# Graph attention hops: near rows gathered from a table of three bf16 parts, two near tiles in every group

## Chip, cores and metric

The kernel runs on one core of one Trainium2 chip. The metric is the device time of one execution in microseconds. TensorE is called PE (its weight loads PEld), VectorE DVE, ScalarE ACT, GpSimd POOL, SyncE SP, as in the profile. The processor that feeds PE, which computes addresses and waits for semaphores, is PE's sequencer (PEldq or PEq in the rows).

## What is computed

The input is a graph of 6250 nodes with 64 features and 200000 edges (source `head`, destination `tail`, one of 50 types). Two layers follow one another. The first, a relational attention in two hops, is the one that the change is about:

```
def agg(emb):
    a_input = jnp.concatenate([emb[head], emb[tail]], axis=-1)
    h = a_input @ fc_w.T + fc_b
    e = jnp.sum(h * rel_e, axis=-1)
    e = jnp.where(e > 0, e, LEAKY_SLOPE * e)
    m = jax.ops.segment_max(e, head, num_segments=N)
    ex = jnp.exp(e - m[head])
    denom = jax.ops.segment_sum(ex, head, num_segments=N)
    w = ex / denom[head]
    agg_emb = jax.ops.segment_sum(emb[tail] * w[:, None], head, num_segments=N)
    return agg_emb + emb
```

After each hop the rows are normalised. Then come a layer norm, a graph convolution whose weight is made by a GRU cell from large matrices, and another layer norm.

## The kernel before, in words

**Stages.** The first stage sorts the edges into tiles while the GRU's weights are read (to about 1066 us). A short stage prepares the hops. Each hop is one Block with a program for every engine; between the hops a Block normalises and builds the tables anew. Then the graph convolution runs to the end.

**Groups.** The edges are sorted by the block of their head (50 blocks of 125 nodes) and cut into groups of KT = 4 tiles of P = 128 edges, so 512 edges a group, 408 live groups in a hop. A round is UNROLL = 8 groups; `pipelined` writes eight groups out in the body of a hardware loop and runs the stages of different groups in one step: in step i PE does `sums` of group i-7, `scores` of i-2, `spread` of i-4, `turn_prob` of i-6 and `gather` of i-1, in this order.

**The tail rows.** Each edge needs the row of its tail: 64 features, a one, and R = 50 scores (TW = 115 columns). It is had in two ways. POOL reads it from DRAM with an indirect DMA, one for each tile (line 1525, `rows<-tab_d`). Or it is "near": the tile's tails lie in few blocks of the table `tab` in SBUF, and PE multiplies a one-hot matrix `hot_near`, made by DVE (line 1709), with those blocks (`gather`, line 1555). Even groups have two near tiles, one over GW = 2 blocks and one over GW_B = 3, and POOL gathers two tiles; odd groups have one near tile over two blocks, and POOL gathers three. `hot_near` and `tab` are f32.

**What PE's sequencer does in a gather.** Before it, an empty matmul on `zero_t` (line 1543) clears the bank. A hardware loop over the sweeps (here one pass) follows, with the wait for `near_rdy`. The blocks' numbers come from `pe_words`, one word for two groups, read into registers once a round (line 83): a shift and a mask give the number, and fused register instructions give the address of each matmul whose right side is `ds(at + b, 1)` or, in `scores` (line 1583), `a_split[:, ds(bb, 1), j, :]`.

**Waits.** `turn_prob` (line 1572) turns the exponentials, ACT copies them to `prob` (line 1619), and the next step's `sums` (line 1593) waits for `prob_rdy`, for POOL's rows (`landed`) and for `added`; a wait of line 38 is one of the helper `wait`. `gather` waits for `kept` (ACT has copied the last gather out, line 1639) and `near_rdy`. DVE and ACT each run one program of the same steps; SP loads `lo_wide` and `code_wide`, the rows from which the one-hot matrices are made, four groups ahead. The loop of rounds is line 112.

**Around the hops.** The stage before the hops gathers records of the near tiles on POOL (line 1101, six columns of 112 groups) and of all tiles (line 1105), and DVE makes the code rows and words from them. `finish` normalises after a hop (lines 1285 to 1295). The table for POOL is stored in DRAM at line 335. In the last stage line 1949 has a similar form: three matmuls for each address.

Of the kernel before, what the change touches and what calls it, by code (L numbers as in the profile page):

```python
# [5 lines left out]
ALU = mybir.AluOpType  # L6
# [14 lines left out]
KT = 4  # L21
# [57 lines left out]
def blocks_from(eng, table, i0, n, top, each):  # L79

    words = -(-n // each)
    at = i0 // each if isinstance(i0, int) else i0 >> (each // 2)
    _, v = eng.bass.values_load_multi_w_load_instructions(
        table[0:1, ds(at, words)], engines=(eng.engine,), min_val=0, max_val=2 ** 30 - 1,
        skip_runtime_bounds_check_because="a word holds four numbers of six bits")
# [16 lines left out]
def pipelined(eng, n, body, table=None, top=0, link=None, each=2):  # L102
# [22 lines left out]
def gnn_kernel(nc, x, src, dst, typ, relT, fc_w, fc_b, w_ih, w_hh, h_col, h_mat, b_ih, b_hh, out):  # L125
# [53 lines left out]
    NEAR_COLS = 6  # L179
# [3 lines left out]
    NBW = MAX_NEAR * GW_B  # L183
    FAR_REL = 90
# [10 lines left out]
    with ExitStack() as ctx:  # L195
# [45 lines left out]
        row_all = sb("row_all", [P, max(PLACES, LIST_COLS + 3 * NW)], I32)  # L241
# [5 lines left out]
        PIECES_BEFORE, IDX_BEFORE = PIECES // RING * 16, 3 * 16  # L247
# [93 lines left out]
        with ExitStack() as ph:  # L341
# [61 lines left out]
            tile_w = sb1("tile_w", [P, 5, CHUNKS + NEAR_COLS])  # L403
            tile_g = sb1("tile_g", [P, 3, CHUNKS + NEAR_COLS])
            tile_h = sb1("tile_h", [P, 3, CHUNKS + NEAR_COLS])
            tile_i = sb1("tile_i", [P, 3, CHUNKS + NEAR_COLS], I32)
# [55 lines left out]
            behind, behind_n = (sort_b.bitcast(F32)[:, j * SLOT_COLS * NB:(j + 1) * SLOT_COLS * NB]  # L462
                                .rearrange("p (c b) -> p c b", b=NB) for j in range(2))
            assert 2 * SLOT_COLS * NB <= SORT
# [183 lines left out]
            def _(dve):  # L648
# [269 lines left out]
                k_f, q_f, odd_f, is_a, is_b, is_r, low, tmp1 = (tile_c[:, j:j + 1] for j in range(8))  # L918
# [4 lines left out]
                link(dve.tensor_scalar(tile_k[:, 0:1], tile_k[:, 1:2], 1, None, ALU.bitwise_and))  # L923
                link(dve.tensor_copy(odd_f, tile_k[:, 0:1]))
                link.mark(dve.tensor_scalar(is_a, k_f, 0.0, None, ALU.is_equal))
                link.mark(dve.tensor_scalar(low, odd_f, -1.0, 1.0, ALU.mult, ALU.add))
                link.sync()
                link(dve.scalar_tensor_tensor(out=is_b, in0=k_f, scalar=1.0, in1=low, op0=ALU.is_equal, op1=ALU.mult))
                link(dve.tensor_tensor(is_r, is_a, is_b, ALU.add))
                link(dve.tensor_scalar(is_r, is_r, -1.0, 1.0, ALU.mult, ALU.add))  # L930
                link.mark(dve.tensor_tensor(low, is_b, is_r, ALU.subtract))
                link(dve.scalar_tensor_tensor(out=tmp1, in0=k_f, scalar=-2.0, in1=odd_f, op0=ALU.add, op1=ALU.add))
                link.mark(dve.tensor_tensor(tmp1, tmp1, is_r, ALU.mult))
                link(dve.scalar_tensor_tensor(out=k_f, in0=is_r, scalar=3.0, in1=is_a, op0=ALU.mult, op1=ALU.add))
                link(dve.tensor_scalar(is_a, is_a, -1.0, 1.0, ALU.mult, ALU.add))
                for j, v in enumerate((k_f, is_a, low, is_r, tmp1)):
                    link.mark(dve.tensor_copy(tile_w[:, j, 0:CHUNKS], v.broadcast_to([P, CHUNKS])))
                link.mark(dve.memset(tile_w[:, 0, CHUNKS:CHUNKS + 4], 1.0))
                link.mark(dve.memset(tile_w[:, 1:3, CHUNKS + 4:], 1.0))
# [3 lines left out]
                link(dve.tensor_scalar(group_no[:, CHUNKS + 4:], iota_f[:, 0:2], float(GN), part_f[:], ALU.mult, ALU.add))  # L943
                link.mark(dve.tensor_scalar(group_no[:, CHUNKS + 4:], group_no[:, CHUNKS + 4:], 2.0, None, ALU.mult))
# [11 lines left out]
                link(dve.tensor_tensor(tile_g[:, 2], tile_g[:, 2], tile_g[:, 1], ALU.add))  # L956
                link(dve.tensor_scalar(tile_h[:], tile_g[:], 1.0, None, ALU.add))
                link(dve.tensor_copy(tile_i[:], tile_h[:]))
                link(dve.tensor_scalar(tile_i[:], tile_i[:], 1, None, ALU.logical_shift_right))
                link(dve.tensor_copy(tile_h[:], tile_i[:]))  # L960
                link.mark(dve.tensor_tensor(tile_h[:, 0], tile_h[:, 0], tile_h[:, 1], ALU.subtract))
                link.mark(dve.tensor_tensor(tile_h[:, 2], tile_h[:, 2], tile_h[:, 1], ALU.subtract))
                link.mark(dve.tensor_tensor(tile_g[:, 0], tile_g[:, 0], tile_g[:, 1], ALU.subtract))
                link.mark(dve.tensor_tensor(tile_g[:, 2], tile_g[:, 2], tile_g[:, 1], ALU.subtract))
                link.sync()
                for v, j in ((tile_g[:, 0], 0), (tile_g[:, 2], 1), (tile_h[:, 0], 2), (tile_h[:, 2], 3)):
                    link.mark(dve.tensor_tensor(v, v, tile_w[:, j], ALU.mult))
                link.sync()
# [1124 lines left out]
```

## Time and profile before

| | |
|---|---|
| median of 3 runs | 5189.71 us (5189.45 to 5191.02) |
| the profiled execution | 5187.74 us |
| its span, first to last instruction | 5185.9 us |
| mean granted clock of TensorE | 0.899 |
| PE, PEld, DVE, ACT, POOL busy | 4116.0, 3327.7, 3702.4, 2328.1, 3224.1 us |
| both hops, first to last empty matmul | 1391 us each |

The profile is of one execution. Busy times are of the engine proper: register instructions, branches and semaphores of a sequencer don't count as busy, and idle time with no releaser in the profile is put down to "issue". PE's matmuls are pipelined, so its busy share isn't its use of the array. An f32 matmul shows as two records. In a line view the columns are: instruction and count, shortest/median/longest duration in ns, first and last start in us.

### The profile page before, as it was taken

What the parts mean: (1) busy time and instruction counts of PE and PEld (TensorE: products, weight loads), DVE (VectorE), ACT (ScalarE), POOL (GpSimd) and SP (SyncE); (2) the same over time, 40 slices, a digit from 0 to 9 for tenths busy, and PEclk for the clock granted to TensorE, in tenths of its full rate; (3) what the DMA queues carried; (4) which work ended last, traced back from release to release, by engine and by line L of the source; (5) the groups of instructions that cost most, each with busy time, mean ns of one, the idle gap of its engine ahead of it and who ended that gap; (6) DMA issues with size and microseconds to landing.
All of it is one profiled execution on the core that took longest, in us unless ns stands there. A gap on an engine that the chain in (4) does not pass through costs nothing. (4 is left out here: it accounts for less than half of the span.)

```text
span 5185.9 us, 194597 instructions
## 1 busy us (share of the span) xinstructions
PE 4116.0 (79%) x51067; PEld 3327.7 (64%) x51068; DVE 3702.4 (71%) x11149; ACT 2328.1 (45%) x5659; POOL 3224.1 (62%) x3241
## 2 busy tenths in 40 slices
PE   2666666629999999999759999999999478888874
PEld 0001111119999999999759999999999356666664
DVE  7988488647777777777767777777777545555555
ACT  6201000016666666666536666666666112222221
POOL 0055677637777777777447777777777067777774
PEclk7667888759999999999879999999999589899897
DMA  7999999936556666566356565665566133333332
GB/s 269 421 410 411 419 419 417 410 86 165 157 160 159 160 159 160 159 159 158 78 142 162 156 161 159 162 158 160 157 161 153 21 68 68 69 69 69 69 69 47
DMA packets 502232, 935.41 MB, mean 180 GB/s; under 512 B 153045, under 2 KB 301966, under 8 KB 452978
## 3 DMA queue, kind: packets, MB, share of 16 engines
q1 hardware_dynamic: 397729, 759.23, 45.5%
q0 software_dynamic: 103328, 174.55, 14.2%
q8 instruction: 59, 0.97, 0.1%
q10 hardware_dynamic: 1072, 0.31, 0.0%
q14 instruction: 44, 0.35, 0.0%
HBM read 917.50 MB, written 14.15 MB: 180 GB/s over the span
## 5 line engine op out<-in xcount | busy, mean ns | idle before, releaser
L1525 POOL DMA_INDIRECT rows<-tab_d,stage_idx x2040 | 1963.0, 962 | 922.7 <-issue 380.1
L1593 PE MATMUL ps_g<-rows,prob 128*128 128x65 f32 x6528 | 867.0, 276 | 188.8 <-issue 148.1
L1593 PEld LDWEIGHTS ps_g<-rows,prob 128*128 128x128 f32 x6528 | 795.7, 192 | 270.3 <-issue 270.3
L1908 POOL DMA_INDIRECT tab<-y_d,stage_src x768 | 732.6, 954 | 369.0 <-issue 174.9
L1619 ACT ACTIVATE prob<-ps_p 128x512 f32<-128x512 f32 x816 | 487.4, 597 | 873.9 <-PE ps_p L1572 774.7
L596 PE MATMUL ps_gate<-ring,h_sb 128*1 128x512 f32 x3072 | 551.7, 802 | 387.9 <-DMA ring<-w_ih 192.5
L1555 PE MATMUL ps_t<-tab,hot_near 128*128 x5712 | 834.0, 286 | 13.3 <-DVE hot_near L1709 11.5
L1555 PEld LDWEIGHTS ps_t<-tab,hot_near 128*128 128x128 f32 x5712 | 707.0, 193 | 23.3 <-issue 13.9
L1682 DVE CUSTOM_DVE_ANT_0 masked<-lower,ps_s,m_old 128x512 f32<-128x512 bf16 x816 | 609.8, 747 | 138.9 <-DVE x_sum L1673 99.1
L533 POOL DMA_INDIRECT rec_d<-arena,row_all x294 | 346.4, 1178 | 468.2 <-PE ps_gate L596 415.9
L2000 DVE TENSOR_SCALAR to_node<-wins_list,row_all 128x384 bf16<-128x384 bf16 x864 | 289.9, 340 | 461.8 <-PE ps_all L1949 439.6
L1643 ACT ACTIVATE lower<-arena,far_bias 128x512 bf16<-128x512 bf16 x816 | 582.8, 714 | 0.0
L1624 ACT ACTIVATE prob_t<-masked,m_new 128x512 f32<-128x512 f32 x816 | 581.3, 712 | 0.4 <-DVE m_new L1682 0.4
L2062 ACT ACTIVATE arena<-ps_all 128x384 bf16<-128x384 f32 x432 | 212.1, 491 | 803.9 <-PE ps_all L1936 799.4
L1709 DVE TENSOR_SCALAR hot_near<-arena,node_code 128x640 f32<-128x640 bf16 (+1 forms) x816 | 385.9, 473 | 250.0 <-issue 230.1
L1564 PE MATMUL ps_s<-ident_f,score 128*128 128x128 f32 x3264 | 515.3, 281 | 0.0
L596 PEld LDWEIGHTS ps_gate<-ring,h_sb 128*1 128x1 f32 x3072 | 41.3, 81 | 714.6 <-DMA ring<-w_ih 440.4
L1572 PE MATMUL ps_p<-ident_f,prob_t 128*128 128x128 f32 x3264 | 491.8, 273 | 0.0
L1949 PE MATMUL ps_all<-arena,to_node 128*128 128x64 bf16 x7776 | 458.6, 203 | 3.2
L1583 PE MATMUL ps_x<-a_split,hot_t 128*128 x9792 | 442.2, 184 | 0.4
L1949 PEld LDWEIGHTS ps_all<-arena,to_node 128*128 128x128 bf16 x7776 | 375.5, 102 | 90.2 <-issue 11.5
L1580 PE MATMUL ps_x<-far_type,hot_t 128*128 128x50 bf16 x3264 | 402.4, 185 | 0.0
(477 smaller groups left out, 6535.6 us busy)
## 6 DMA issues: line engine op xcount, KB each, us to landing
arena<-lo_d SPq DMA_DIRECT2D x816, 256.0 KB
ring<-w_ih SPq DMA_DIRECT2D x192, 1024.0 KB
ring<-w_hh SPq DMA_DIRECT2D x192, 1024.0 KB
arena<-code_d SPq DMA_DIRECT2D x408, 160.0 KB
rows<-tab_d,stage_idx POOLq DMA_INDIRECT x2040
arena<-list_lo_d SPq DMA_DIRECT2D x216, 128.0 KB
arena<-code_d SPq DMA_DIRECT2D x408, 64.0 KB
tab<-y_d,stage_src POOLq DMA_INDIRECT x768
```

Source lines behind the costliest of these rows:

```text
L596: mm = pe.matmul(ps_gate[32 * j:32 * j + 1, r % 2, :], lhsT=h_sb[:, pc:pc + 1], rhs=ring[:, n % RING, j, :], start=(pc == 0), stop=(pc == ...
L1525: pool.indirect_dma_start(out=rows[:, h * 4 + g, k, :], out_offset=None, in_=tab_d[hop], in_offset=bass.IndirectOffsetOnAxis(ap=stage_idx[ ...
L1555: mm = pe.matmul(ps_t[:, k * TW:(k + 1) * TW], lhsT=hot_near[:, p, at0 + b, :], rhs=tab[:, ds(at + b, 1), 0:TW].rearrange("p a c -> p (a c)"),
L1564: mm = pe.transpose(ps_s[:, p, k * P:(k + 1) * P], score[:, p, k:k + 1].broadcast_to([P, P]), ident_f[:])
L1572: mm = pe.transpose(ps_p[:, k * P:(k + 1) * P], prob_t[:, p, k * P:(k + 1) * P], ident_f[:])
L1593: mm = pe.matmul(ps_g[:, p, 0:C + 1], lhsT=prob[:, p, k * P:(k + 1) * P], rhs=rows[:, u, k, 0:C + 1], start=(k == 0), stop=(k == KT - 1))
L1619: act.activation(prob[:, q, :], ps_p[:], ACT.Copy).then_inc(prob_rdy, 1)
L1624: act.activation(prob_t[:, q, :], masked[:, q, :], ACT.Exp, bias=m_new[:, q:q + 1], scale=-1.0)
L1643: act.activation(lower[:, (u - 1) % 4, :].rearrange("p (k e) -> p k e", k=KT), lo_wide[:, (u - 1) % 8].rearrange("p (k s e) -> p k s e", k ...
L1682: dve.tensor_tensor_reduce(masked[:, p, :], lower[:, (u - 5) % 4, :], ps_s[:, p, :], 1.0, m_old[:, p:p + 1], ALU.add, ALU.min, m_new[:, p: ...
L1908: pool.indirect_dma_start(out=rows[:, g, k].rearrange("p j c -> p (j c)"), out_offset=None, in_=y_d, in_offset=bass.IndirectOffsetOnAxis(a ...
L1949: mm = pe.matmul(ps_total[:, ds(slots[j % KT] + k, 1), :].rearrange("p a c -> p (a c)"), lhsT=to_node[:, j % 4, k * P:(k + 1) * P], rhs=go ...
```

## The change

- A second table `tab_bf` of bf16 holds each row as three parts whose sum is the f32 value, and `gather` multiplies each block's three parts one after the other into the same sum. `hot_near` is bf16.
- Every group has two near tiles, over two and three blocks; POOL gathers the two others in every group. A word of `pe_words` belongs to one group. The table has 51 blocks rather than 75; the late tile's first block is set to 0 where a sweep would begin behind the table.
- `Parts` makes the parts: ACT casts, POOL subtracts, twelve casts and eight subtractions for each hop, in the Blocks before the hops.
- The working buffers of a hop lie in `tab`, which is free then. `finish` of the first hop starts from `x0`; that of the second adds the three parts up.
- In the stage before the hops there are eight near columns rather than six, and fewer small operations to place the tiles.

Not shown: those placing operations, the code rows of the late tile for all groups, and the new places of buffers in the last stage.

```diff
-    at = i0 // each if isinstance(i0, int) else i0 >> (each // 2)
+    at = i0 if each == 1 else i0 // each if isinstance(i0, int) else i0 >> (each // 2)
...
-def pipelined(eng, n, body, table=None, top=0, link=None, each=2):
+def pipelined(eng, n, body, table=None, top=0, link=None, each=1):
...
-    NEAR_COLS = 6
+    NEAR_COLS = 8
+    NEAR = 2
     HEAD = (2 * GE, (GW + GW_B) * P)
     TW = C + 1 + R
     MAX_NEAR = -(-NB // GW)
     NBW = MAX_NEAR * GW_B
+    NBT = -(-NB // GW_B) * GW_B
+    OVER = 64 - (NBT - GW_B + 1)
+    assert 0 <= OVER and NBW - GW_B + OVER < 128
...
-                self.project = Project(ph, hop, tab, p12, P, 2 * R, rows_rdy, turned, ps)
+                self.project = Project(ph, hop, tab, p12, C + 1, 2 * R, rows_rdy, turned, ps)
...
+        tab_all = sb("tab_all", [P, NBT * 3 * TW + NBT * 3 * TW % 2], BF16)
+        tab_bf = tab_all[:, 0:NBT * 3 * TW].rearrange("p (b j w) -> p b j w", b=NBT, j=3)
...
-        pe_words, act_words = (row_all[0:1, LC * P + j * NW:LC * P + (j + 1) * NW] for j in range(2))
+        act_words, pe_words = row_all[0:1, LC * P:LC * P + NW], first_b[0:1, 0:NG + 8]
...
+        class Parts:
+
+
+            CASTS = ((0, 0), (1, 0), (0, 1), (1, 1), (0, 2), (1, 2), (2, 0), (3, 0), (2, 1), (3, 1), (2, 2), (3, 2))
+            RESTS = ((0, 0), (1, 0), (0, 1), (1, 1), (2, 0), (3, 0), (2, 1), (3, 1))
+
+            part_rdy, rest_rdy = fc_ld, piece_ld[RING - 1]
+
+            def __init__(self, hop, scores, ready=None):
+                self.scores, self.ready = scores, ready
+                self.parts_before = FC_BEFORE + hop * len(self.CASTS)
+                self.rests_before = PIECES_BEFORE + hop * len(self.RESTS)
+
+            def whole(self, unit):
+                lo, hi = halves[unit % 2]
+                return tab[:, lo:hi, 0:C] if unit < 2 else self.scores(lo, hi)
+
+            def part(self, unit, j):
+                lo, hi = halves[unit % 2]
+                return tab_bf[:, lo:hi, j, 0:C] if unit < 2 else tab_bf[:, lo:hi, j, SC:SC + R]
+
+            def rest(self, unit):
+                lo, hi = halves[unit % 2]
+                w = C if unit < 2 else R
+                at = NB * W + lo * C
+                return tab[:].rearrange("p b w -> p (b w)")[:, at:at + (hi - lo) * w].rearrange("p (b w) -> p b w", w=w)
+
+            def cast(self, act, n):
+                unit, j = self.CASTS[n]
+                if j == 0:
+                    if self.ready:
+                        self.ready(act, unit)
+                    src = self.whole(unit)
+                else:
+                    act.wait_ge(self.rest_rdy, self.rests_before + self.RESTS.index((unit, j - 1)) + 1)
+                    src = self.rest(unit)
+                act.activation(self.part(unit, j), src, ACT.Copy).then_inc(self.part_rdy, 1)
+
+            def pool(self, pool):
+                for unit, j in self.RESTS:
+                    pool.wait_ge(self.part_rdy, self.parts_before + self.CASTS.index((unit, j)) + 1)
+                    pool.tensor_tensor(self.rest(unit), self.rest(unit) if j else self.whole(unit), self.part(unit, j),
+                                       ALU.subtract).then_inc(self.rest_rdy, 1)
...
-                        (pe_words, 2, (behind(group_first, 1, 2), behind(group_block, 2, 2), behind(group_first, 0, 2),
-                                       behind(group_block, 1, 2), first_b[0:1, :])),
+                        (pe_words, 1, (behind(group_first, 1, 1), behind(group_block, 2, 1), behind(first_b, 1, 1))),
...
+            if old is None:
+                step(dve.tensor_tensor(emb, tab_bf[:, lo:hi, 0, 0:C], tab_bf[:, lo:hi, 1, 0:C], ALU.add))
+                step(dve.tensor_tensor(emb, emb, tab_bf[:, lo:hi, 2, 0:C], ALU.add))
+            step(dve.tensor_tensor(emb, emb if old is None else old[:, lo:hi], sq, ALU.add))
...
+                                parts.pool(pool)
...
-                                tables.scalar(act, {3: lambda: norm_root(act, 2, *halves[1])})
+                                tables.scalar(act, {3: lambda: norm_root(act, 2, *halves[1]), 5: lambda: parts.cast(act, 0),
+                                                    **{8 + n: lambda n=n: parts.cast(act, 1 + n) for n in range(5)}})
+                                for n in range(6, len(parts.CASTS)):
+                                    parts.cast(act, n)
...
+                in_tab = tab[:].rearrange("p b w -> p (b w)")
+                rows = in_tab[:, 0:8 * KT * W].rearrange("p (u k w) -> p u k w", u=8, k=KT)
+                at = 8 * KT * W
+                masked, prob_t, prob = (in_tab[:, at + j * 2 * GE:at + (j + 1) * 2 * GE].rearrange("p (i e) -> p i e", i=2)
+                                        for j in range(3))
+                at += 6 * GE
...
+                lower = in_tab[:, at:at + 2 * GE].bitcast(BF16).rearrange("p (i e) -> p i e", i=4)
+                at += 2 * GE
+                hot_near = in_tab[:, at:at + (GW + GW_B) * P].bitcast(BF16).rearrange("p (i b e) -> p i b e", i=2, b=GW + GW_B)
+                assert at + (GW + GW_B) * P <= NBW * W
...
-                                for k in range(near_tiles(g), KT):
+                                for k in range(NEAR, KT):
                                     if k == KT - 1:
                                         wait_tick(pool, tick, p_turned, g0 + g - 6)
-                                    elif k > near_tiles(g):
-                                        wait_tick(pool, tick, x_rdy, g0 + g - 2)
...
-                                parts = [(0, 0, GW, first + w * GW)]
-                                if near_tiles(u) == 2:
-                                    parts.append((1, GW, GW_B, first_late + w * GW_B))
+                                tiles = [(0, 0, GW, first + w * GW)]
+                                late = pe.snap(first_late + w * GW_B)
+                                tiles.append((1, GW, GW_B, late * (1 - ((late + OVER) >> 6))))
                                 pe.wait_ge(near_rdy, sweeps * g + (w + 1))
-                                for k, at0, width, at in parts:
+                                for k, at0, width, at in tiles:
                                     at = pe.snap(pe.bass.s_assert_within(
-                                        at, 0, NBW - width, skip_runtime_bounds_check_because=
+                                        at, 0, NBT - width, skip_runtime_bounds_check_because=
                                         "the first block is held so low that the last sweep ends in the table"))
                                     for b in range(width):
-                                        mm = pe.matmul(ps_t[:, k * TW:(k + 1) * TW], lhsT=hot_near[:, p, at0 + b, :],
-                                                       rhs=tab[:, ds(at + b, 1), 0:TW].rearrange("p a c -> p (a c)"),
-                                                       start=False, stop=(b == width - 1), skip_group_check=True)
+                                        for j in range(3):
+                                            mm = pe.matmul(ps_t[:, k * TW:(k + 1) * TW], lhsT=hot_near[:, p, at0 + b, :],
+                                                           rhs=tab_bf[:, ds(at + b, 1), j, :].rearrange("p a c -> p (a c)"),
+                                                           start=False, stop=(j == 2), skip_group_check=True)
...
-                                gather(i - 1, (u - 1) % 8, (u - 1) % 2, number(0), number(2) if near_tiles(u - 1) == 2 else None)
+                                gather(i - 1, (u - 1) % 8, (u - 1) % 2, number(0), number(2))
...
-                                n = near_tiles(v)
+                                n = NEAR
...
-                                    n = near_width(u)
+                                    n = GW + GW_B
```

## Rows read from the trace of the kernel before

**Rows 1.** Page, part 1: busy time, share and instructions of each engine.
```profile
PE 4116.0 (79%) x51067; PEld 3327.7 (64%) x51068; DVE 3702.4 (71%) x11149; ACT 2328.1 (45%) x5659; POOL 3224.1 (62%) x3241
```

**Rows 2.** Windows, both hops: length; PE, PEld, DVE, ACT, POOL busy; clock; DMA share, GB/s.
```profile
1140.00:2530.00 1390.00, 1294.93 (x16217) 1250.24 (x16218) 1090.15 (x3650) 950.13 (x2423) 982.19 (x1020) 1.00 0.62 159
...
2637.00:4027.00 1390.00, 1294.22 (x16207) 1249.69 (x16208) 1091.04 (x3647) 950.14 (x2423) 980.81 (x1020) 0.99 0.61 159
```

**Rows 3.** Line view of L1543, first hop; one per group of 512 edges.
```profile
L1543 PE MATMUL ps_t<-zero_t x408: 163/167/179, 1139.0 to 2530.2; 128*128 128x1 bf16 x136
```

**Rows 4.** Timeline of PE, three groups at 2005 us.
```profile
2004.71 0.17 PE L1543 MATMUL ps_t<-zero_t 128*128 128x1 bf16 x1
...
2005.61 1.08 PE L1593 MATMUL ps_g<-rows,prob 128*128 128x65 f32 x8 [0.19 <-issue]
...
2007.84 0.17 PE L1543 MATMUL ps_t<-zero_t 128*128 128x1 bf16 x1
...
2010.01 1.08 PE L1593 MATMUL ps_g<-rows,prob 128*128 128x65 f32 x8 [0.80 <-issue]
...
2012.24 0.17 PE L1543 MATMUL ps_t<-zero_t 128*128 128x1 bf16 x1
```

**Rows 5.** Timeline of all engines, the two groups before.
```profile
2001.33 0.17 PE L1543 MATMUL ps_t<-zero_t 128*128 128x1 bf16 x1
...
2002.45 0.97 PEld L1593 LDWEIGHTS ps_g<-rows,prob 128*128 128x128 f32 x8
...
2004.61 0.10 PEld L1543 LDWEIGHTS ps_t<-zero_t 128*128 128x128 bf16 x1
...
2004.91 0.60 ACT L1619 ACTIVATE prob<-ps_p 128x512 f32<-128x512 f32 x1 [0.98 <-PE ps_p L1572]
...
2005.58 0.97 PEld L1593 LDWEIGHTS ps_g<-rows,prob 128*128 128x128 f32 x8 [0.34 <-issue]
```

**Rows 6.** Line views, whole run: PE's sequencer (PEldq) works addresses out.
```profile
L1555 PEldq FUSED_REGOPS  x2856: 60/65/153, 1144.7 to 4027.7; - x191
...
L1583 PEldq FUSED_REGOPS  x2448: 46/46/51, 1146.2 to 4029.7; - x189
```

**Rows 7.** Line views, 2000.5 to 2002.4 us: sequencer at a gather of two tiles.
```profile
L1555 PEldq FUSED_REGOPS  x5: 60/65/135, 2000.9 to 2001.8; - x5
...
L1555 PEldq ALU_OP  x4: 36/36/36, 2000.7 to 2001.3; - x4
...
L38 PEldq EVENT_SEMAPHORE  x2: 51/51/51, 2002.2 to 2002.4; - x2
```

**Rows 8.** Line views, 2004.7 to 2010 us: wait for prob, next gather, round's end.
```profile
L38 PEldq EVENT_SEMAPHORE  x1: 753/753/753, 2004.8 to 2004.8; - x1
...
L1555 PEldq ALU_OP  x4: 36/36/36, 2007.2 to 2007.8; - x4
...
L38 PEldq EVENT_SEMAPHORE  x1: 51/51/51, 2009.9 to 2009.9; - x1
```

**Rows 9.** Line views of two lines with several addresses in a row.
```profile
L1583 PEldq FUSED_REGOPS  x3: 46/46/46, 2006.1 to 2006.3; - x3
...
L1583 PEldq ALU_OP  x2: 36/36/36, 2005.9 to 2006.0; - x2
...
L1949 PEldq FUSED_REGOPS  x3: 51/55/55, 4300.3 to 4300.6; - x3
```

**Rows 10.** Line views: loads of table words into PE's registers, four and eight.
```profile
L83 PEldq TENSOR_LOAD <-row_all x104: 328/332/348, 1138.6 to 4025.1; - x104
...
L1924 PEldq TENSOR_LOAD <-window x24: 587/592/602, 4154.0 to 5092.4; - x24
```

**Rows 11.** Groups by line: work of the kinds that lie around the hops.
```profile
L1101 POOL DMA_INDIRECT arena<-rec_d,tile_at x6 | 5.6, 933 | 1.7 <-issue 1.7
...
L1289 DVE TENSOR_TENSOR tab<-tab,acc 128x1536 f32<-128x1536 f32 (+1 forms) x4 | 7.3, 1825 | 0.1
...
L1099 POOL MEMSET tab<- 128x3200 f32 x1 | 2.8, 2764 | 50.0 <-POOLq L341 50.0
```

More of the change, by code:

```diff
@@ L81, in blocks_from @@
     words = -(-n // each)
-    at = i0 // each if isinstance(i0, int) else i0 >> (each // 2)
+    at = i0 if each == 1 else i0 // each if isinstance(i0, int) else i0 >> (each // 2)
     _, v = eng.bass.values_load_multi_w_load_instructions(
         table[0:1, ds(at, words)], engines=(eng.engine,), min_val=0, max_val=2 ** 30 - 1,
-        skip_runtime_bounds_check_because="a word holds four numbers of six bits")
+        skip_runtime_bounds_check_because="a word holds at most five numbers of six bits")
     def number(u, field):
@@ L917, in _ @@
                 link(dve.tensor_scalar(tile_k[:, 1:2], part_i[:], 2, None, ALU.logical_shift_right))
-                k_f, q_f, odd_f, is_a, is_b, is_r, low, tmp1 = (tile_c[:, j:j + 1] for j in range(8))
+                k_f, q_f, by_group, by_count, extra = (tile_c[:, j:j + 1] for j in range(5))
                 link.mark(dve.tensor_copy(k_f, tile_k[:, 0:1]))
@@ L922, in _ @@
                 link.sync()
[L923 to L936, printed above, removed]
+                link.mark(dve.tensor_scalar(by_group, k_f, float(NEAR), 1.0, ALU.is_ge, ALU.add))
+                link(dve.tensor_scalar(by_count, k_f, float(NEAR), None, ALU.min))
+                link(dve.tensor_tensor(extra, k_f, by_count, ALU.subtract))
+                for j, v in enumerate((by_group, by_count, extra)):
                     link.mark(dve.tensor_copy(tile_w[:, j, 0:CHUNKS], v.broadcast_to([P, CHUNKS])))
-                link.mark(dve.memset(tile_w[:, 0, CHUNKS:CHUNKS + 4], 1.0))
-                link.mark(dve.memset(tile_w[:, 1:3, CHUNKS + 4:], 1.0))
+                link.mark(dve.memset(tile_w[:, 0, CHUNKS:], 1.0))
+                link.mark(dve.memset(tile_w[:, 1, CHUNKS + 4:], 1.0))
                 group_no = tile_g[:, 0]
@@ L1272, in _ @@
                 act.activation(dis[:], dis[:], ACT.Sqrt).then_inc(sq_rdy, 1)
+                for n in range(len(parts.CASTS)):
+                    parts.cast(act, n)
                 act.wait_ge(s_rdy, 1)
@@ L1278, in gnn_kernel, with finish @@
         norm_sq, norm_rdy = sem("norm_sq"), sem("norm_rdy")
-        halves = ((0, half_cut), (half_cut, NB))
-        def finish(dve, step, n, lo, hi):
+        def finish(dve, step, n, lo, hi, old=None):
             def wide(v):
@@ L1316, in gnn_kernel, with made @@
                         tables = Tables(st, hop, rows_rdy)
+                        def made(act, unit):
+                            if unit < 2:
+                                act.wait_ge(rows_rdy, unit + 1)
+                            else:
+                                act.wait_ge(tables.project.taken, len(cuts4) // 2 if unit == 2 else len(cuts4))
+                        parts = Parts(hop, lambda lo, hi: tables.a_all[:, lo:hi, R:2 * R], made)
                         def sbl1(name, shape, dt=F32):
@@ L1429, in gnn_kernel @@
                 hot_t = sbh("hot_t", [P, 2, KT, 2, P], BF16)
-                hot_near = sbh("hot_near", [P, 2, GW + GW_B, P])
-                lower = sbh("lower", [P, 4, GE], BF16)
                 x_sum = sbh("x_sum", [P, KT, R])
```

94 lines of the change are left out of this document (39 added, 55 removed).

## The prediction, made blind

> **What bounds the kernel now.** The page comes first: PE is busy for 79% of the span and no other engine for more than 71% [rows 1]. The windows then show that the two hops are two thirds of the time, 1390 us of steady work each, with PE busy for 93% of it, the clock fully granted, and DVE, ACT and POOL busy for 1090, 950 and 982 us [rows 2]. There are 408 groups in a hop, and the empty matmul that opens a gather stands once in each: 1139.0 to 2530.2 us, so 1391.2 us for 407 steps, 3.42 us a group, 27.35 us for a round of eight [rows 3]. The sum below goes by the groups, so their kinds have to be told apart.
>
> The timeline of PE gives three of them, from one empty matmul to the next: 3.13 us (2004.71 to 2007.84), 4.40 us (2007.84 to 2012.24), and before them 3.38 us (2001.33 to 2004.71) [rows 4, 5]. Three things bound them.
> - After a gather of one tile (two blocks) PE stands still: its sequencer waits 753 ns from 2004.8 us [rows 8], until the probabilities' copy on ACT, 4.91 to 5.51, is done, and the sums' weights load at 5.58 [rows 5]. That is a loop from PE's turn over ACT's copy to PE's sums, and it doesn't get shorter with a shorter gather. From the empty load at 4.61 to 5.58 there are 0.97 us in which a gather is free.
> - After a gather of two tiles (five blocks) the array itself is late, by 3.38 less 3.13 = 0.25 us.
> - At the end of a round neither holds. The array waits 0.80 us for "issue" [rows 4]. This is PE's sequencer, the processor that computes addresses, waits for semaphores and hands matmuls to the array. Its rows are to be read as a third engine. It starts a two-tile gather at 2000.7 and is past the wait before the sums at 2002.25: 1.55 us [rows 7]. From the release of that wait, 2004.8 + 0.75 = 2005.55, it needs until 2007.2 to be at the next gather: 1.65 us [rows 8]. At the round's end it needs from 2007.2 to 2009.95, which is 2.75 us, thus 1.2 us over the 1.55 [rows 8]. The three make 1.65 + 1.55 + 1.2 = 4.40 us, exactly the slow group of [rows 4]. So the sequencer is already the bound once in eight groups, and in the others it has 3.38 - 3.20 = 0.18 us to spare.
>
> **The change, part by part.** *The near gather on PE.* Per pair of groups 7 f32 matmuls go and 30 bf16 ones come, 15 in each group. Every matmul whose table block is a register needs its address worked out by one fused register instruction, and an address serves again only if block and part are the same. This can be counted: line 1555 has 2856 of them, 816 groups by 3.5 blocks, and line 1583, where a block has three parts, has 2448, 816 by 3 [rows 6]. The parts of a block don't share one. So the new gather has 15 addresses where the long one had 5.
>
> The price of one more address: in the scores, two ALU steps and two more addresses lie between 2005.9 and 2006.3, 0.10 us a step; in the last stage the three addresses of a tile lie from 4300.3 to 4300.6, 0.15 us a step with three matmuls between [rows 9]; in the old gather six steps take 0.9 us (2000.9 to 2001.8), 0.15 us, with longer instructions of 60 to 135 ns [rows 7]. The added ones are of the 46 ns kind of line 1583, so I take 0.12 us, between 0.10 and 0.15. Ten of them: 1.2 us. Folding the late tile's first block back to zero adds a sum, a shift, a difference and a product of two registers. No row shows that chain; the shift is an ALU step of 0.1 us, the rest another fused instruction of the first-in-a-tile kind, 0.2 us, together 0.3 us, at least 0.1 and at most 0.5. One shift goes, as a word now belongs to one group: -0.1 us.
>
> Sequencer in a gather: 1.55 + 1.2 + 0.3 - 0.1 = 2.95 us. With the 1.65 us from the sums to the gather a group takes **4.60 us**, and both older bounds (3.13 and 3.38 us) are covered by it. At the round's end 1.2 us come on top, and eight words are loaded instead of four: 592 ns for eight against 332 for four [rows 10], +0.26 us. A round takes 8 x 4.60 + 1.2 + 0.26 = 38.26 us. A hop: 407 / 8 x 38.26 = 1946.5 us, less 1391.2 = +555.3. Two hops: **+1111 us**.
>
> *The array.* No row shows a bf16 matmul of 115 columns here; the 50 column ones stand closer than the f32 ones, which take 1.12 us for ten records (2001.33 to 2002.45) [rows 5], 0.11 us each. So 15 lie below 1.65 us, less than the 2.95 us in which they are handed over: nothing, in either direction. The Trainium skill, "TensorE: Matmul & The Clock Gate", section "Back-to-back issue gap", gives columns / 2.4 + 2.5 ns, an estimate of 50 ns each and 0.76 us for fifteen. By that rule alone the gather would fit in the free 0.97 us and the change would win; it is the first rival.
>
> *POOL, DVE, SP.* POOL gathers 4 tiles a pair, not 5; it was busy 982 of 1390 us and isn't the bound [rows 2]: nothing. DVE writes hot_near as bf16, always for five blocks: at 1090 / 408 = 2.7 us a group before, it is hidden by 4.60 us. ACT at 2.3 us likewise; a two-tile copy in every group is 0.1 us of that slack. SP's wider code rows come at a DMA share of 0.62 [rows 2], which the longer groups lower. If the sequencer were no cover, ACT's loop (3.13 us) still would be.
>
> *Around the hops.* Before them: two more record gathers on POOL in front of PE's turns, 0.93 us + 0.3 us idle each [rows 11], 2.5 us; wider small operations on DVE, some 4 us. The twelve casts on ACT and eight subtractions on POOL have no row; a POOL memset writes 3200 elements in 2.76 us [rows 11], so a subtraction of 1600 takes from 1.4 us up, say to 4: 11 to 32 us in all. Before the first hop POOL is idle for longer than that behind its gathers, and between the hops during the store of the table. Both cover them, though ACT's casts can delay the tables' second half: +4 us (0 to 20). At the end, the embedding is put together again from three parts, four DVE operations of 1.83 us [rows 11]: +7.3 us, on the path. Together **+17 us**.
>
> Sum: the profiled execution's own time 5187.74 + 1111 + 17 = 6316 us; the median of the runs shown is 2 us above that execution, so **6318 us**.
>
> **The rivals.**
> - *Faster, by the array.* If the sequencer gets through 15 addresses while the array is busy with older work, the gather fits in the 0.97 us; every group is bound by ACT's loop at 3.13 us, the round's end at 4.40 + 0.26. A round is 7 x 3.13 + 4.66 = 26.57 us, a hop 1351.7, so 2 x -39.5 + 17 = -62: 5128 us. It decides if the sequencer needs less than 3.13 - 1.65 = 1.48 us for the new gather, less than the old one's 1.55. Against it: the round's end, where 1.65 + 1.55 + 1.2 fits to 0.01 us; the steps lie in series. Chance 0.04.
> - *The parts share an address* (the compiler puts the part's offset into the matmul). Sequencer: 1.65 + 1.55 + 0.3 - 0.1 = 3.40 us; round 28.66 us; hop 1458: +134 + 17, 5341 us. Against it stand the 2448 of [rows 6]. Chance 0.05.
> - *The clock falls.* The array would idle much of each group. From the sums at 2005.61 to the empty matmul at 2007.84 are 2.23 us of array work [rows 4]; at 1.2 GHz, the lower of the two levels, 4.46 us. The gather, below 1.65 us now, say half of that, takes 1.6 us then: 6.06 us a group. A round is 8 x 6.06 + 1.46 = 49.9 us, a hop 2540, 2 x 1149 + 17: 7503 us. Against it: the 0.80 us pause of each round leaves the granted clock at 1.00 [rows 2], and the new pauses are shorter. Chance 0.04.
>
> **How the numbers follow.** My forecast has 0.87. Its range: addresses at 0.10 or 0.15 us are -0.2 or +0.3 us a group, the folding -0.2 or +0.2; taken together as independent, -0.28 and +0.36 us by 814 groups, -230 and +293 us: 6090 to 6610. Outside lie the rivals (0.13) and the worst corners of the forecast, two in ten in all. A change under 0.2% (10 us) can't be told from none here. Only the first rival is faster, 0.04; "same" needs a price between two rivals, 0.01; slower 0.95.
>
> **What would show it.** Right: empty matmuls 4.6 us apart and 6.1 at the round's end; 15 fused register instructions per gather at the matmul line; the array's idle time before the new gather's matmuls, put down to "issue"; ACT's and DVE's waits longer, nothing waiting for POOL; granted clock near 1. The address price is wrong if the gather's matmuls stand other than 0.12 us apart. The whole is wrong if the groups stand at 3.1 us (array or ACT's loop bound), if the fused instructions number five per gather, or if the granted clock in a hop is well under 1.

## The result, and the profile after

The changed kernel takes 6451.9 us (median of 4 runs, 6442.04 to 6460.53) against 5189.58 us before: a ratio of 1.2432, 95% interval 1.2411 to 1.2454. The forecast was 6318 us, between 6090 and 6610. It is slower, by the mechanism forecast, and 134 us more than its likeliest value.

The profile shows the busy line of its page, then the windows of both hops and the empty matmul's line in each (columns as in [rows 1 to 3]). The profiled execution took 6453.63 us, its span is 6451.8 us.

```profile
PE 4996.4 (77%) x57596; PEld 3903.0 (60%) x57598; DVE 3693.0 (57%) x11129; ACT 2474.6 (38%) x5683; POOL 2846.6 (44%) x2853
```
```profile
1170.00:3160.00 1990.00, 1730.71 (x19445) 1536.87 (x19445) 1066.39 (x3646) 1006.59 (x2423) 770.24 (x813) 0.90 0.43 114
3285.00:5280.00 1995.00, 1718.27 (x19451) 1522.92 (x19451) 1065.73 (x3649) 1007.69 (x2423) 769.46 (x813) 0.91 0.43 114
```
```profile
L1581 PE MATMUL ps_t<-zero_t x408: 163/167/211, 1164.9 to 3163.0; 128*128 128x1 bf16 x136
...
L1581 PE MATMUL ps_t<-zero_t x408: 163/167/211, 3279.5 to 5283.8; 128*128 128x1 bf16 x136
```

The hops take 1998.1 and 2004.3 us, where they took 1391.2 each: +1220.0 of the 1265.9 us between the two profiled executions. DVE and ACT do about the work of before and POOL 212 us less a hop, in 1.44 times the time [rows 2]. PE, which by its busy share was the bound, is now busy for 87% of a hop instead of 93%. The granted clock in the hops fell from 1.00 and 0.99 to 0.90 and 0.91, which the forecast had not. The sum by place, forecast beside it: hops +1220 (+1111); before the first hop +25.9 (+10.5), between the hops +9.9 (0), behind them +10.1 (+7.3).

**An ordinary group.** PE's timeline from the sums of one group to those of the next:

```profile
2001.31 1.08 PE L1632 MATMUL ps_g<-tab 128*128 128x65 f32 x8
...
2003.10 0.60 PE L1611 MATMUL ps_p<-ident_f,tab 128*128 128x128 f32 x4
2003.54 0.17 PE L1581 MATMUL ps_t<-zero_t 128*128 128x1 bf16 x1
2003.56 0.48 PE L1594 MATMUL ps_t<-tab_all,tab 128*128 x6
2004.43 1.28 PE L1594 MATMUL ps_t<-tab_all,tab 128*128 x9 [0.39 <-issue]
2005.90 0.29 PE L1632 MATMUL ps_g<-tab 128*128 128x65 f32 x1 [0.18 <-issue]
```

From sums to sums are 4.59 us. The array is done with the older work at 2003.70, takes the six matmuls of the new gather that are ready, and then waits twice, 0.39 and 0.18 us, each time for "issue". Nine matmuls take 1.28 us from the first's start to the last's end; the last starts 8 steps after the first, and with one matmul's 0.22 us taken off that is 0.13 us a step. A step that long isn't the array's pace: below, sixteen of 256 columns stand 0.109 us apart. The sequencer's rows of the same gather, and of the whole run:

```profile
L1594 PEldq FUSED_REGOPS  x16: 46/48/135, 2002.9 to 2005.4; - x16
...
L1594 PEldq ALU_OP  x3: 32/36/36, 2002.8 to 2003.9; - x3
L1594 PEldq MOVE  x1: 29/29/29, 2004.2 to 2004.2; - x1
```
```profile
L1594 PEldq FUSED_REGOPS  x13056: 46/48/153, 1170.0 to 5285.0; - x198
```

Fifteen addresses and one instruction of the fold, 16 by 816 = 13056, where there were 2856 [rows 6]. The gather occupies the sequencer from 2002.8 to the wait before the sums at 2005.85, 3.0 us (forecast 2.95).

**A round's end.** PE's timeline, then its weight loads:

```profile
1978.62 1.29 PE L1594 MATMUL ps_t<-tab_all,tab 128*128 x9 [0.47 <-issue]
1981.51 1.94 PE L1632 MATMUL ps_g<-tab 128*128 128x65 f32 x8 [1.60 <-issue]
...
1983.94 1.09 PE L1603 MATMUL ps_s<-ident_f,score 128*128 128x128 f32 x4
1984.83 1.06 PE L1611 MATMUL ps_p<-ident_f,tab 128*128 128x128 f32 x4
1985.68 0.21 PE L1581 MATMUL ps_t<-zero_t 128*128 128x1 bf16 x1
```
```profile
1981.48 1.78 PEld L1632 LDWEIGHTS ps_g<-tab 128*128 128x128 f32 x8 [1.70 <-issue]
```

In the 1.6 us gap the sequencer closes the loop of sweeps, jumps to the head of the loop of rounds and loads eight words:

```profile
L112 PEldq COMPARE_BRANCH  x1: 230/230/230, 1980.1 to 1980.1; - x1
...
L83 PEldq TENSOR_LOAD <-first_b x1: 594/594/594, 1980.5 to 1980.5; - x1
```

That much was forecast. What follows wasn't: the sums take 1.94 us instead of 1.08, the transposes of `spread` (line 1603) and `turn_prob` (line 1611) 1.09 and 1.06 instead of 0.63 and 0.60. The windows of this kernel say why (clock third from the end):

```profile
1974.00:1979.70 5.70, 4.99 (x57) 4.16 (x56) 3.25 (x11) 3.24 (x9) 2.78 (x3) 1.00 0.18 36
...
1981.50:1984.50 3.00, 2.99 (x27) 3.00 (x28) 0.61 (x3) 0.00 (x0) 0.26 (x1) 0.50 0.92 215
```

At the end of the pause the granted clock falls from 1.00 to 0.50, which is the lower of the two levels (1.2 of 2.4 GHz), and the step from empty matmul to empty matmul is 8.06 us (1977.62 to 1985.68) instead of the 6.06 forecast. The sequencer runs ahead meanwhile, so the next step is shorter (3.9 us in the median). Over the rounds the median at the end is 7.34 us in the first hop and 8.02 in the second. Taken together, the two steps are 11.5 and 11.6 us in the mean, for a forecast of 6.06 + 4.60 = 10.66, so a round loses 0.9 to 1.0 us there, and not the 2 us that the one step shows.

This happened at 98 of the 102 round's ends of the two hops. The trace has 66 more falls of the clock within the rounds, behind pauses of about 0.4 us. They cost next to nothing: in the five middle steps of a round the sequencer goes from one wait of line 1580 to the next in 4.57 to 4.65 us in the mean, falls included. In the old kernel, with its 0.80 us pause [rows 4], the clock didn't fall once in the hops.

### The profile page after: what moved, and what is told of

Same layout as the page of the kernel before. It is cut to its first block and busy times, and to the rows that moved or that the text cites. A ratio compares the mean times of both kernels' runs of the same rounds, so it can differ in the third digit from the quotient of the medians.

```text
span 6451.8 us, 217688 instructions
## 1 busy us (share of the span) xinstructions
PE 4996.4 (77%) x57596; PEld 3903.0 (60%) x57598; DVE 3693.0 (57%) x11129; ACT 2474.6 (38%) x5683; POOL 2846.6 (44%) x2853
## 5 line engine op out<-in xcount | busy, mean ns | idle before, releaser
L1563 POOL DMA_INDIRECT tab<-tab_d,stage_idx x1632 | 1545.7, 947 | 2513.6 <-PE ps_g L1632 1926.0
L1594 PE MATMUL ps_t<-tab_all,tab 128*128 x12240 | 1400.4, 233 | 278.7 <-issue 267.6
L1594 PEld LDWEIGHTS ps_t<-tab_all,tab 128*128 128x128 bf16 x12240 | 1022.3, 105 | 581.1 <-issue 365.7
L1632 PE MATMUL ps_g<-tab 128*128 128x65 f32 x6528 | 955.7, 293 | 272.8 <-issue 226.7
L1658 ACT ACTIVATE tab<-ps_p 128x512 f32<-128x512 f32 x816 | 487.4, 597 | 1633.7 <-PE ps_p L1611 1559.4
L1632 PEld LDWEIGHTS ps_g<-tab 128*128 128x128 f32 x6528 | 862.9, 206 | 358.9 <-issue 356.0
L1721 DVE CUSTOM_DVE_ANT_0 tab<-tab,ps_s,m_old 128x512 f32<-128x512 bf16 x816 | 609.5, 747 | 264.1 <-PE ps_s L1603 124.6
L1682 ACT ACTIVATE tab<-arena,far_bias 128x512 bf16<-128x512 bf16 x816 | 581.4, 713 | 0.0
L1663 ACT ACTIVATE tab<-tab,m_new 128x512 f32<-128x512 f32 x816 | 581.2, 712 | 0.1
L1611 PE MATMUL ps_p<-ident_f,tab 128*128 128x128 f32 x3264 | 565.4, 302 | 0.0
```

Source lines behind the costliest of these rows:

```text
L1563: pool.indirect_dma_start(out=rows[:, h * 4 + g, k, :], out_offset=None, in_=tab_d[hop], in_offset=bass.IndirectOffsetOnAxis(ap=stage_idx[ ...
L1594: mm = pe.matmul(ps_t[:, k * TW:(k + 1) * TW], lhsT=hot_near[:, p, at0 + b, :], rhs=tab_bf[:, ds(at + b, 1), j, :].rearrange("p a c -> p ( ...
L1611: mm = pe.transpose(ps_p[:, k * P:(k + 1) * P], prob_t[:, p, k * P:(k + 1) * P], ident_f[:])
L1632: mm = pe.matmul(ps_g[:, p, 0:C + 1], lhsT=prob[:, p, k * P:(k + 1) * P], rhs=rows[:, u, k, 0:C + 1], start=(k == 0), stop=(k == KT - 1))
L1658: act.activation(prob[:, q, :], ps_p[:], ACT.Copy).then_inc(prob_rdy, 1)
L1663: act.activation(prob_t[:, q, :], masked[:, q, :], ACT.Exp, bias=m_new[:, q:q + 1], scale=-1.0)
```

## The experiments

Times of the kernel before beside these runs: 5187.27 us for the first four, 5186.62 for the next two, 5182.58 for the last three. "Groups" are steps between empty matmuls, medians. The edits are against the changed kernel, where nothing else is said.

**1. One address for the three parts.** All fifteen matmuls stay; parts 2 and 3 of a block are not read, and their share is left out of the sums.

```diff
-    rhs=tab_bf[:, ds(at + b, 1), j, :]
+    rhs=tab_bf[:, ds(at + b, 1), 0, :]
```

> The changed kernel, but all three matmuls of a block read the first part, so that one address serves the three; the parts that are left out are missing in the sums, and the number and size of the matmuls stay. Sequencer theory: ten of fifteen addresses go, 10 x 0.12 us of the 4.6 us of a group, so 3.4 us a group, a round of 28.7 us, and 5370 us in all (up to 5470 if the clock falls at the round's end as it does in the changed kernel). Array theory (fifteen bf16 matmuls and weight loads are what takes the time): nothing changes, 6450 us. Five fused register instructions per gather are to be seen in place of fifteen.

Measured: 5378.33 us (5369.66 to 5381.33), ratio 1.0364 (1.0347 to 1.0382). The compiler reuses the address, and the sequencer's row shows six instructions a gather (4896 = 816 x 6), five addresses and the fold:

```profile
L1594 PEldq FUSED_REGOPS  x4896: 60/72/152, 1169.7 to 4214.5; - x196
```

Groups fell to 3.26 to 3.34 us, hops to 1461.9 and 1462.6. With every matmul, column and weight load still there, 1074 us of the change's 1262 are gone. So most of the loss lies in the addresses.

**2. Parts 2 and 3 of 16 columns only.** Array work goes, addresses stay. What those two parts have beyond 16 columns is left out of the sums.

```diff
-    mm = pe.matmul(ps_t[:, k * TW:(k + 1) * TW], ..., rhs=tab_bf[:, ds(at + b, 1), j, :], ...)
+    n = TW if j == 0 else 16
+    mm = pe.matmul(ps_t[:, k * TW:k * TW + n], ..., rhs=tab_bf[:, ds(at + b, 1), j, 0:n], ...)
```

> The changed kernel, but the second and third part's matmuls are 16 columns wide rather than 115, so most of those parts is left out; fifteen addresses stay. Sequencer theory: groups stay at 4.6 us and the whole at 6450 us within 30 us. Array theory: 1725 columns a group become 735, so the gather should shorten by about half and the whole fall by some hundreds of us. If the clock is what counts, fewer columns could lower the granted clock and make it slower.

Measured: 6598.38 us in one run, 146 us *more* than the changed kernel. If the array at its full clock were the bound it would have won; the third branch of the expectation came true. The windows show the clock:

```profile
1180.00:3230.00 2050.00, 1807.45 (x19368) 1665.79 (x19368) 1074.83 (x3635) 986.70 (x2417) 767.23 (x805) 0.77 0.42 110
```

With shorter matmuls at the same sequencer pace the clock is at 0.77 in the hop, for 0.90. A short fall within a round changes little: at 1990.83 to 1995.37 us the array runs without a pause, with the clock at 0.62, and the sequencer still takes 4.6 us from one gather to the next (line 1580, 1992.1 to 1996.7). Behind a round's end the clock now stays low for longer:

```profile
2015.70:2025.70 10.00, 9.59 (x81) 9.36 (x82) 3.70 (x13) 2.39 (x6) 2.84 (x3) 0.50 0.68 166
```

Here the array is nearly always busy, and the step of the sequencer that starts at 2017.8 takes 5.7 us, because its waits now last until the array is done. The steps between empty matmuls lie mostly between 3.5 and 6.1 us. That the clock accounts for the whole of the 146 us wasn't tested by itself, with a filler beside the narrow matmuls.

**3. Without the fold.** (Here one sweep is enough, so the fold never acts.)

```diff
-    late = pe.snap(first_late + w * GW_B)
-    tiles.append((1, GW, GW_B, late * (1 - ((late + OVER) >> 6))))
+    tiles.append((1, GW, GW_B, first_late + w * GW_B))
```

> The changed kernel without setting the late tile's first block back to 0 (with one sweep, as here, it never does that). Sequencer theory: one register move and one fused instruction go, 0.24 us of each group by the changed kernel's trace, so 4.35 us a group and 6450 - 195 = 6255 us (6200 to 6330). Array theory: no change.

Measured: 6255.0 us in one run, 197 us less, or 0.24 us a group (197 / 814); groups 4.34 to 4.38 us. The fold costs 0.24 us, not 0.3, as the groups' medians say too (4.36 for 4.60). This is 3% of the kernel for a product that here always is the number itself.

**4. The pause at the round's end filled.** Sixteen matmuls of zeros, into columns of a bank that nobody reads, after the last gather of a round.

```diff
+    if u == 7:
+        wait(pe, added, i - 7)
+        for _ in range(16):
+            pe.matmul(ps_g[:, 1, 128:384], lhsT=zero_t[:], rhs=wins_list[:, 0:256],
+                      start=False, stop=True, skip_group_check=True)
```

> The changed kernel with sixteen extra matmuls of zeros (256 columns, fixed addresses, into an unused part of ps_g) behind the last gather of each round, which keep the array busy while the sequencer works on the round's end. Clock theory (a pause of 1.7 us there is followed by half the clock, and the step takes 7.3 to 8.1 us in place of 6.1): the granted clock in a hop rises from 0.90 to near 1, the step falls to 6.1 to 6.5 us, and the whole by 100 to 180 us to about 6300 us. Rival (the long step is sequencer work alone, or instruction fetch): the same time, or up to 40 us more.

Measured: 6388.36 us (6385.98 to 6390.41), ratio 1.2319 (1.2298 to 1.2339): work added, 63.5 us won. PE's timeline at a round's end:

```profile
2009.70 1.91 PE L1650 MATMUL ps_g<-wins_list,zero_t 128*128 128x256 bf16 x16
2011.45 1.03 PE L1632 MATMUL ps_g<-tab 128*128 128x65 f32 x8
...
2012.72 0.63 PE L1603 MATMUL ps_s<-ident_f,score 128*128 128x128 f32 x4
```

The transposes take 0.63 us again, the round's end 6.23 us, and the clock in the hops is 0.95. The direction was right, but the gain is less than half of what I expected (63.5 for about 150 us) and outside the 100 to 180 us that I gave. No fall follows a round's end any more. Within the rounds there are still 91 in both hops, although no pause there is longer than 0.55 us; here is one of them, with PE busy throughout:

```profile
1234.65:1237.95 3.30, 3.30 (x26) 3.07 (x26) 2.15 (x9) 1.58 (x5) 1.78 (x2) 0.50 0.12 30
```

The steps' medians in a round add up to 38.6 us, against 38.26 forecast. Of these 0.34 us some 0.1 lie in the step before the round's end, which is as much longer than the others in runs without a filler (4.43 and 4.46 for 4.36 us in experiment 3, 3.42 and 3.49 for 3.30 in experiment 1). The rest, some 0.25 us, I put down to the filler's own work (6.23 for 6.06 at the round's end, 4.72 for 4.60 behind it); this is an estimate. So the clock cost 63.5 us and some 25 us (0.25 by 102 rounds) that the filler's price hides, and not the 150 us expected.

**5. The new distribution in the old table.** Two near tiles in every group and two gathers of POOL, but f32 rows, f32 matmuls and no parts. The lines are against the kernel before.

```diff
+    NEAR = 2
...
-                def near_tiles(u):
-
-                    return 2 - u % 2
...
-def pipelined(eng, n, body, table=None, top=0, link=None, each=2):
+def pipelined(eng, n, body, table=None, top=0, link=None, each=1):
```

> Half of the change alone: the kernel before with two near tiles in every group (over two and three blocks, words and code rows for each group, POOL gathers two tiles), but the f32 table, f32 one-hot matrices and f32 matmuls, and nothing of the parts. If PE bounds the hops, every group costs what a two-tile group cost, 3.38 us, and the round's end 4.40 + 0.26: a round of 28.3 us for 27.3, so about +100 us, 5290 us. If POOL's gathers had a share in the time before, it is faster than before. Of the 1262 us that the whole change costs, the parts then carry over 1100.

Measured: 5282.21 us (5280.15 to 5285.15), ratio 1.0190 (1.0173 to 1.0207). Every group is a long one of the kernel before, 3.38 us, with hops of 1437.8 and 1436.5 us:

```profile
L1507 PE MATMUL ps_t<-zero_t x408: 163/167/167, 1148.5 to 2586.3; 128*128 128x1 bf16 x136
```

So the relief of POOL brings nothing, and more near work on PE costs 96 us. The first hop starts 9.5 us later than before (1139.0), a share of the setup that isn't the parts'; between the hops lie 98.9 us, 7.7 less than in the kernel before.

**6. POOL's subtractions replaced by memsets.** Parts 2 and 3 are then zero and their share of the sums is left out; the hops' program is unchanged.

```diff
-    pool.tensor_tensor(self.rest(unit), self.rest(unit) if j else self.whole(unit), self.part(unit, j),
-                       ALU.subtract).then_inc(self.rest_rdy, 1)
+    pool.memset(self.rest(unit), 0.0).then_inc(self.rest_rdy, 1)
```

> The changed kernel with POOL's subtractions replaced by memsets to zero, so the second and third part are zero. Port theory (a POOL subtraction that reads two operands keeps DVE's table operations waiting, 2.8 to 7.3 us where 0.7 us are needed): the 1024-element operations of the stage before the hops come back to 0.7 us, and the first empty matmul from 1164.9 to about 1147 us; between the hops some 5 us less; 6430 us in all. Rival (the delay is the wider work itself and two more record gathers): no more than 3 us.

Measured: 6418.23 us in one run, 35 us less than the profiled execution of the changed kernel. The first empty matmul stands at 1150.5 us, not 1164.9, and 100.7 us lie between the hops, not 116.5: 14.4 and 15.8 us less, where I expected 18 and 5. DVE's timeline before the first hop in the changed kernel, with POOL's, and then the same DVE instruction of this run (its line number is one lower from there on):

```profile
1105.76 7.25 DVE L1179 TENSOR_SCALAR arena<-arena 112x1024 int32<-112x1024 int32 x1
1112.93 0.68 DVE L1180 TENSOR_SCALAR arena<-arena 112x1024 int32<-112x1024 int32 x1
...
1118.43 2.95 DVE L1185 TENSOR_SCALAR arena<-arena 112x1024 int32<-112x1024 int32 x1
```
```profile
1100.07 12.38 POOL L1056 TENSOR_TENSOR tab<-tab,tab_all 128x1536 f32<-128x1536 f32 x4
1115.28 11.34 POOL L1056 TENSOR_TENSOR tab<-tab,tab_all 128x1200 f32<-128x1200 f32 x4 [2.82 <-ACT tab_all L1051]
```
```profile
1102.80 0.92 DVE L1178 TENSOR_SCALAR arena<-arena 112x1024 int32<-112x1024 int32 x1
```

While POOL subtracts, a DVE instruction that takes 0.92 us in this run lasts 7.25, ending 0.6 us after POOL's four do (1100.07 + 12.38 = 1112.45). In the gap until 1115.28 DVE runs at its own pace, then it is held again. Beside POOL's memsets the later ones, 2.76 to 2.95 us above, still take 1.28 to 1.63 us. The Trainium skill, "SBUF — State Buffer", section "SBUF: two separate sides", says that DVE (with two SBUF inputs or in a mode that uses both its ports) and GpSimd share a pair of ports under an exclusive lock, the loser waiting for the whole instruction. By these rows the trace agrees that DVE waits, and shows more: 7.25 us is longer than one subtraction (12.38 / 4 = 3.1 us).

**7. One address and no fold.** Experiments 1 and 3 together; parts 2 and 3 are left out of the sums.

> The changed kernel with all three matmuls of a block on part 0 (five addresses a gather) and without the fold of the late tile's first block; parts 2 and 3 are left out of the sums. Sequencer theory: 1.65 + 1.55 - 0.1 = 3.10 us a group, so for the first time the sequencer lies under ACT's loop (3.13 us): groups at 3.13 us, round end about 4.6 us, a hop near 1350 to 1370 us, in all about 5150 to 5190 us, thus no slower than the kernel before, with the same 30 bf16 matmuls and three-part table work as the changed kernel. If the array or the fifteen matmuls themselves cost something that the one-address run hid, groups stay at 3.26 us or more and the time at 5300 us or above.

Measured: 5221.76 us (5219.23 to 5224.27), ratio 1.0074 (1.0058 to 1.0091). The group's step was hit, five of eight at 3.12 us and a sixth at 3.2. The total is 32 us over my upper value. I had the round's end at 4.6 us; it is 4.79 and 4.93 us in the mean, the following steps 3.44 and 3.58, because now and then the clock falls there. The hops are 1379.4 and 1392.1 us, together 11 us shorter than before (1391.2 each), and around them lie 44 us more (24 before, 12.5 between, 7 behind). Fifteen matmuls that the array finds ready take this long:

```profile
2003.36 0.93 PE L1593 MATMUL ps_t<-tab_all,tab 128*128 x15
```

With one matmul's 0.21 us taken off, that is 0.72 us for 14 steps, 0.051 us each, weight loads included. In the hops the array part of the change is free once the sequencer is quick enough.

**8. No fold, and filled.** Experiments 3 and 4 together, one run.

> The changed kernel without the fold and with the 16 filler matmuls at the round's end. If the two terms are independent: no_fold took 197 us off, the filler 63.5 us, together 6452 - 197 - 64 = 6191 us, groups 4.36 us, round end 6.0 us. If the fold's share and the clock's share are the same time seen twice (a shorter round end already keeps the clock up), the time stays at 6225 us or above.

Measured: 6190.21 us, groups 4.34 to 4.38, round's end 5.99 and 5.95 us, hops 1871.2 and 1872.3. The terms add up, and this is the run with a full clock:

```profile
1180.00:3060.00 1880.00, 1724.72 (x20301) 1489.33 (x20299) 1074.29 (x3662) 1022.27 (x2444) 762.56 (x808) 1.00 0.46 120
```

**9. A filler in every group,** six matmuls after each of the other seven gathers of a round, and sixteen at its end.

```diff
-    if u == 7:
+    if stages[7] or u == 7:
...
-        for _ in range(16):
-            pe.matmul(ps_g[:, 1, 128:384], ...
+        for _ in range(16 if u == 7 else 6):
+            pe.matmul(ps_g[:, u % 2, 128:384], ...
```

> As the filler run, and six filler matmuls (0.65 us of array work) after every other gather as well. If falls of the clock within the round still cost time, they go: granted clock near 1.00 in a hop and under 6360 us. If the filler run had already brought back what the clock cost, the clock rises but the time doesn't fall: each group pays for one more wait and six more matmuls in the sequencer, from 6400 up to 6800 us (0 to 0.5 us a group).

Measured: 6697.78 us in one run, with the clock at 1.00 in the hop (0.95 with the filler at the round's end alone):

```profile
1180.00:3280.00 2100.00, 1911.78 (x22225) 1648.39 (x22223) 1057.84 (x3624) 1008.59 (x2411) 757.17 (x803) 1.00 0.41 107
```

Groups take 5.07 us. The second branch holds: a full clock within the round gives nothing back that pays for six more matmuls and a wait, 0.47 us a group. This fits the sequencer's steps in the changed kernel, which the falls within a round leave as they are: the time between groups is the sequencer's at either level, as long as the array at half clock still keeps up.

Not tried: one matmul of 345 columns over the three parts of a block, which would need five addresses with the exact sum. Its three products would stand side by side, so it would need three times the columns of `ps_t` and an addition behind it.

## Why the prediction was right, and where it was off

- **The sequencer as the bound**: right. Experiments 1 and 7 take addresses away (7 the fold too) and nothing of the array's work, and the groups go from 4.60 to 3.3 and 3.12 us, where ACT's loop (3.13) takes over, as worked out from [rows 4, 5].
- **Fifteen addresses at 0.12 us**: right. 13056 fused instructions; the gather takes 3.0 us in the sequencer (2.95), a group 4.55 to 4.62 us (4.60). The ten addresses cost (4.60 - 3.30) / 10 = 0.13 us each. That the group came out at 4.60 to the hundredth is partly luck: 0.1 us more for the addresses stand against 0.06 less for the fold.
- **The fold, 0.3 us**: 0.24, experiment 3. **Eight words, +0.26**: right, the load takes 594 ns.
- **POOL, DVE, SP, ACT hidden**: right. Experiment 5 shows that two gathers rather than three give POOL time and the kernel none.
- **The array's sum**: "15 lie below 1.65 us" held: 0.93 us from the first's start to the last's end (experiment 7). The page's rule that stands beside it in the prediction, columns / 2.4 + 2.5 ns in the Trainium skill, "TensorE: Matmul & The Clock Gate", section "Back-to-back issue gap", agrees: 50 ns by the rule, 0.051 us measured. What it leaves out is the sequencer. The rival by the array fell with the result itself; experiment 7 shows it with a quicker sequencer, 3.12 us a group. That of a shared address fell by the count of 13056; experiment 1 made it by hand: 5378 us, for 5341 forecast.
- **The clock**: the term that was mis-sized, +109 us over the forecast in the hops. I set it against the 0.80 us pause of before and wrote that "the new pauses are shorter". At the round's end this is false. There 1.2 + 0.26 = 1.46 us of sequencer follow straight on the last matmul handed over, and the array, which in the old kernel was still at older work, has nothing left: my own terms gave a pause of 1.5 us, and it is 1.6 in the median. Within the round it is true (0.39 us), and yet the clock fell there too, 66 times, which I had ruled out; only the cost was nothing, since the sequencer was the bound. So this rival came true in part, and cost at the round's end. Filled, the pause gives 63.5 us back (experiment 4), and the filler's own price hides some 25 more. Another 12 us or so are the step before the round's end, 0.1 us longer in every run; I found no reason for it. The 8 us or so that are left of the 109 stay open.
- **Around the hops**: the step "both cover them" failed, +46 us for +17 (my terms add up to 17.8). I priced POOL's subtractions by a memset's row [rows 11], counted them as hidden in POOL's idle time, and didn't ask whom a POOL instruction with two inputs keeps waiting. A subtraction is 3.0 us in the median, within my 1.4 to 4 (one took 5.1), and POOL had the time; DVE didn't. Of the 25.9 before the first hop 14.4 go with the subtractions (experiment 6) and 9.5 come with the distribution alone (experiment 5). Between the hops the stage is 15.8 us shorter without them, 5.9 us less than in the kernel before. That figure is rough, as the same stage took 116.0 to 123.0 us in the runs that leave it as it is. Behind the hops it is 10.1, where 7.3 were forecast for the four additions.

## What to carry to other kernels

Count the register-addressed operands of an inner step before splitting one operand into several: here each distinct address cost 0.13 us of PE's sequencer, more than a matmul of 256 columns with a fixed one (0.109 us), and fifteen in place of five cost 1074 us in a kernel of 5190, although the array had room for all of them (0.051 us each). Where PE's idle time says "issue", read the sequencer's own instructions as a further engine, and look for what ends up behind a loop's end, since a pause there may also cost the clock. Work put on POOL while DVE is on the path isn't hidden just because POOL is idle.

## What the runs showed of the hardware

- The granted clock fell to half behind 98 of the 102 pauses of 1.6 us at the round's ends, and behind none of 0.80 us in the kernel before. The pause alone doesn't decide: at nearly the same one it fell 67 times of 102 in experiment 3 (1.6 us, groups of 4.36 us) and 39 times in experiment 1 (1.5 us, groups of 3.30 us), and with no pause over 0.55 us it still fell 91 times in experiment 4. The Trainium skill, "TensorE: Matmul & The Clock Gate", Part 1, tells of a gate with a full and a half rate that follows the engine's activity; the levels agree, 1.00 and 0.50.
- Less work on the array made the kernel slower: 2/3 of the gather's matmuls cut from 115 to 16 columns, 0.77 clock, +146 us. Useless matmuls made it faster: -63.5 us.
- Sixteen matmuls of 256 columns with a fixed address and weights loaded anew stand 0.109 us apart (1.91 us less one of 0.27, over 15 steps), against 0.13 us for 115 columns with an address in a register. Fifteen of 115 columns that were ready stand 0.051 us apart (experiment 7).
- A subtraction on POOL of 1536 elements a partition (f32 less bf16) took about 3.1 us (12.38 / 4) and a row of four held a DVE instruction, which takes 0.92 us beside memsets, for 7.25 us.
